# Memory stage of a two-layer graph network: the weighted sums of gathered rows as 64x64 diagonal blocks in the four quadrants of TensorE

### What is the reference?

```python
q = (x @ Wq + bq).reshape(-1, 8, 128)            # x: the normed rows; 8 heads
s1 = einsum('bhc,hnc->bhn', q[..., :64], keys[:, 0])   # 256 keys for each half
s2 = einsum('bhc,hnc->bhn', q[..., 64:], keys[:, 1])
# top 8 of each half, the 64 sums of pairs, top 8 of those: scores, indices
w_d = w_down[indices]                            # (N, 8, 8, 512)
w_u = w_up[indices]
inner = einsum('bd,bhkd->bhk', x, w_d)
vals = relu(inner) * softmax(scores, axis=-1)
out = einsum('bhk,bhkd->bd', vals, w_u)          # added to x
```

### Which lines change?

Each slot's 128x128 diagonal is cut into its two 64x64 blocks that are not zero. `diag` keeps only 64 columns: row p has its number in column p mod 64 (`eye2`, the sum of the identity's halves, is scaled in place of the identity). A slot is now two matmuls, of partitions 0 to 63 and of 64 to 127. Even picks write to the PSUM partitions that they read, odd picks to the other half, so two picks that follow each other use the four quadrants of the array. The row half `i` writes bank `i` of `acc`, which has two banks now. At a tile's end ScalarE copies the four quarters to `sums` in SBUF, so that partitions fit (`keep_sums`), and VectorE adds both planes of `sums` to x, in the next tile's first pair. PSUM has no bank left, so `psT` becomes the first bank of `psH`.

```diff
-        diag = sb("diag", [P, 2 * TOPK, P])
+        eye2 = sb("eye2", [P, HALF])
+        diag = sb("diag", [P, 2 * TOPK, HALF])
+        sums = sb("sums", [P, 2, D])
...
-        psT, psQ, psS, acc, psH = ps("psT", [P, D]), ps("psQ", [P, 2, D]), ps("psS", [P, 2, D]), ps("acc", [P, D]), ps("psH", [P, 2, D])
+        psQ, psS, acc, psH = ps("psQ", [P, 2, D]), ps("psS", [P, 2, D]), ps("acc", [P, 2, D]), ps("psH", [P, 2, D])
+        psT = psH[:, 0, :]
...
         def add_memory(dve, t):
-            dve.wait_ge(s["slot_free"], (t + 1) * HEADS * TOPK)
-            dve.tensor_tensor(c.x[:, t, :], c.x[:, t, :], acc[:, :], ALU.add).then_inc(s["x2"], 1)
+            dve.wait_ge(s["summed"], 4 * (t + 1))
+            dve.tensor_tensor(c.x[:, t, :], c.x[:, t, :], sums[:, 0, :], ALU.add)
+            dve.drain()
+            dve.tensor_tensor(c.x[:, t, :], c.x[:, t, :], sums[:, 1, :], ALU.add).then_inc(s["x2"], 1)
...
                 use(dve, t, 2 * j + 1)
+                if j == 0 and t > 0:
+                    add_memory(dve, t - 1)
                 if j == 0 and t + 1 < NT:
                     next_rows(dve, t + 1)
...
-                if j == STEPS - 1:
-                    add_memory(dve, t)
-                    if t + 2 < NT:
-                        layer_sum(dve, t + 2)
+                if j == STEPS - 1 and t + 2 < NT:
+                    layer_sum(dve, t + 2)
+            add_memory(dve, NT - 1)
...
-                    act.activation(diag[:, h % 2 * TOPK + k, :], c.ident[:, :], ACT.Relu,
+                    act.activation(diag[:, h % 2 * TOPK + k, :], eye2[:, :], ACT.Relu,
...
+            def keep_sums(t):
+                act.wait_ge(s["slot_free"], (t + 1) * HEADS * TOPK)
+                if t:
+                    act.wait_ge(s["x2"], t)
+                for i in range(2):
+                    own, other = slice(HALF * i, HALF * i + HALF), slice(HALF - HALF * i, P - HALF * i)
+                    act.activation(sums[own, 0, :], acc[own, i, :], ACT.Copy).then_inc(s["summed"], 1)
+                    act.activation(sums[own, 1, :], acc[other, i, :], ACT.Copy).then_inc(s["summed"], 1)
...
-                if j == STEPS - 1 and t + 2 < NT:
-                    layer_root(t + 2)
+                if j == STEPS - 1:
+                    keep_sums(t)
+                    if t + 2 < NT:
+                        layer_root(t + 2)
...
             for k in range(TOPK):
                 nth = (t * HEADS + h) * TOPK + k
                 pe.wait_ge(s["diag"], nth + 1)
-                pe.matmul(acc[:, :], diag[:, h % 2 * TOPK + k, :], ring[:, nth % RING, D:2 * D],
-                          start=h + k == 0, stop=h * TOPK + k == HEADS * TOPK - 1).then_inc(s["slot_free"], 1)
+                for i in range(2):
+                    rows = slice(HALF * i, HALF * i + HALF)
+                    to = rows if k % 2 == 0 else slice(HALF - HALF * i, P - HALF * i)
+                    mm = pe.matmul(acc[to, i, :], diag[rows, h % 2 * TOPK + k, :], ring[rows, nth % RING, D:2 * D],
+                                   start=h == 0 and k < 2, stop=h == HEADS - 1 and k >= TOPK - 2)
+                mm.then_inc(s["slot_free"], 1)
...
                 if j == 0 and t > 0:
-                    pe.wait_ge(s["x2"], t)
+                    pe.wait_ge(s["summed"], 4 * t)
```

More of the change, by code:

```diff
@@ L481 @@
 RING = 16
+HALF = P // 2
 STEPS = HEADS // 2
@@ L510, in stage_layer0 @@
         inner, part, rtotal = sb("inner", [P, 2, TOPK]), sb("part", [P, 2, TOPK]), sb("rtotal", [P, 2])
-        psT, psQ, psS, acc, psH = ps("psT", [P, D]), ps("psQ", [P, 2, D]), ps("psS", [P, 2, D]), ps("acc", [P, D]), ps("psH", [P, 2, D])
-        names = ("w", "number0", "number", "share_in", "layer", "moments", "root", "x1", "moments1", "root1",
-                 "coming", "tr", "xT", "q", "qT", "score", "scored", "best", "found", "soft", "inner", "diag", "slot_free", "x2")
+        psQ, psS, acc, psH = ps("psQ", [P, 2, D]), ps("psS", [P, 2, D]), ps("acc", [P, 2, D]), ps("psH", [P, 2, D])
+        psT = psH[:, 0, :]
+        names = ("w", "number0", "number", "share_in", "layer", "moments", "root", "x1", "moments1", "root1", "eye2",
+                 "coming", "tr", "xT", "q", "qT", "score", "scored", "best", "found", "soft", "inner", "diag", "slot_free",
+                 "summed", "x2")
         s = {n: c.sem("m_" + n) for n in names}
@@ L646, in _ @@
         def _(dve):
+            dve.tensor_tensor(eye2[:, :], c.ident[:, 0:HALF], c.ident[:, HALF:P], ALU.add).then_inc(s["eye2"], 1)
             layer_sum(dve, 0)
@@ L703, in turned_rows @@
                 act.wait_ge(s["tr"], u + 1)
-                act.activation(xT[:, :, :], psT[:, :].rearrange("p (k n) -> p k n", k=KC), ACT.Copy).then_inc(s["xT"], 1)
+                act.activation(xT[:, :, :], psT.rearrange("p (k n) -> p k n", k=KC), ACT.Copy).then_inc(s["xT"], 1)
             def diagonals(t, h):
@@ L708, in diagonals @@
                     act.wait_ge(s["inner"], (t * HEADS + h) * TOPK + k + 1)
-                    act.activation(diag[:, h % 2 * TOPK + k, :], c.ident[:, :], ACT.Relu,
+                    act.activation(diag[:, h % 2 * TOPK + k, :], eye2[:, :], ACT.Relu,
                                    scale=inner[:, h % 2, k:k + 1]).then_inc(s["diag"], 1)
+            def keep_sums(t):
[6 more added lines that the diff above has]
+                    act.activation(sums[own, 1, :], acc[other, i, :], ACT.Copy).then_inc(s["summed"], 1)
+            act.wait_ge(s["eye2"], 1)
             layer_root(0)
```

### What does the profiler show before the change?

The page is one execution under the profiler, slowest core; times in us unless marked ns, Lnnn a source line. Parts: engine busy times, 40 slices in busy tenths (PEclk is TensorE's granted clock), DMA queues, the critical chain, the costliest instruction groups (busy, mean ns, idle before and its releaser), DMA issues. The chain is left out here.

```text
span 2438.2 us, 29083 instructions
## 1 busy us (share of the span) xinstructions
PE 2120.5 (87%) x8808; PEld 1251.0 (51%) x8809; DVE 1400.6 (57%) x3974; ACT 767.4 (31%) x1872; POOL 776.3 (32%) x862
## 2 busy tenths in 40 slices
PE   8988889989989889999879898699999875999992
PEld 4344444444444444444334453488888543777771
DVE  5883277886877878879754054378878531100002
ACT  2023122332332323323321220277777310222220
POOL 0000076666667666667710000011111003111113
PEclk9998999999999999999989898899999975999996
DMA  4012199999999999999960081634522132232434
GB/s 144 5 65 91 61 374 369 344 359 382 338 366 370 347 362 361 368 358 387 401 231 0 16 264 60 187 102 123 146 85 76 36 117 82 104 107 103 172 108 135
DMA packets 149312, 494.26 MB, mean 203 GB/s; under 512 B 21428, under 2 KB 22100, under 8 KB 149072
## 3 DMA queue, kind: packets, MB, share of 16 engines
q0 software_dynamic: 100720, 358.29, 39.7%
q1 hardware_dynamic: 48480, 134.63, 16.6%
HBM read 452.91 MB, written 39.94 MB: 202 GB/s over the span
## 5 line engine op out<-in xcount | busy, mean ns | idle before, releaser
L542 POOL DMA_INDIRECT m_ring<-in_table,m_rows_at x640 | 643.9, 1006 | 323.0 <-PE m_acc L787 156.5
L787 PE MATMUL m_acc<-m_ring,m_diag 128*128 128x512 f32 x1280 | 605.3, 626 | 88.0 <-ACT m_diag L709 86.6
L787 PEld LDWEIGHTS m_acc<-m_ring,m_diag 128*128 128x128 f32 x1280 | 248.9, 199 | 414.8 <-issue 272.7
L602 DVE CUSTOM_DVE_ANT_0 m_ring<-m_ring,m_coming,m_part 128x512 f32<-128x512 f32 x640 | 441.1, 750 | 31.9 <-DMA m_ring<-in_table,m_rows_at 21.8
L709 ACT ACTIVATE m_diag<-ident,m_inner 128x128 f32<-128x128 f32 x640 | 218.7, 394 | 102.8 <-DVE m_inner L602 102.1
L1816 PEld LDWEIGHTS e_psU<-e_rowsT,x_w 128*128 128x128 f32 x1472 | 170.6, 195 | 14.0 <-issue 14.0
L1816 PE MATMUL e_psU<-e_rowsT,x_w 128*128 128x128 f32 x1472 | 171.1, 278 | 2.7 <-DMA x_w<-in_we 1.6
L686 ACT ACTIVATE m_qz<-m_psQ,m_bq 128x128 f32<-128x128 f32 x80 | 29.2, 366 | 455.7 <-PE m_psQ L763 455.6
L1326 DVE TENSOR_TENSOR a_pT<-a_psT,a_pT 128x512 fp32r<-128x512 f32 (+1 forms) x240 | 140.1, 599 | 40.2 <-ACT a_pT L1361 38.0
L1825 PE MATMUL e_psY<-x_w,e_hT 128*128 128x512 f32 x368 | 161.7, 593 | 0.0
L1361 ACT ACTIVATE a_pT<-a_psT 128x512 fp32r<-128x512 f32 (+1 forms) x240 | 122.6, 528 | 97.0 <-PE a_psT L1260 97.0
(11 more groups left out here) (316 smaller groups left out, 2752.4 us busy)
## 6 DMA issues: line engine op xcount, KB each, us to landing
x_w<-in_we SPq DMA_DIRECT2D x16, 2048.0 KB, 11.2
xnT<-edge_log_counts SPq DMA_DIRECT2D x40, 640.0 KB, 4.0
m_ring<-in_table,m_rows_at POOLq DMA_INDIRECT x640, 6.2
qk_parts<-p_parts SPq DMA_DIRECT2D x32, 320.0 KB, 4.3
a_k<-qk_parts SPq DMA_DIRECT2D x32, 320.0 KB, 9.5
edge_shares<-shareT SPq DMA_DIRECT2D x10, 640.0 KB, 3.0
m_share<-edge_shares SPq DMA_DIRECT2D x10, 640.0 KB, 7.2
edge_log_counts<-p_log_cnt SPq DMA_DIRECT2D x10, 640.0 KB, 6.1
```

The source lines that it names most:

```text
L542: pool.indirect_dma_start(ring[:, slot, :], None, ins["table"], bass.IndirectOffsetOnAxis(rows_at[:, h, k:k + 1], 0)).then_inc(s_land[slot ...
L602: dve.tensor_tensor_reduce(ring[:, slot, 0:D], ring[:, slot, 0:D], coming[:, t % 2, :], part[:, b, k:k + 1], 0.0, ALU.mult, ALU.add, inner ...
L787: pe.matmul(acc[:, :], diag[:, h % 2 * TOPK + k, :], ring[:, nth % RING, D:2 * D], start=h + k == 0, stop=h * TOPK + k == HEADS * TOPK - 1 ...
```

### How long did it take before?

| | |
|---|---|
| median of 3 runs | 2433.98 us (2432.14 to 2443.15) |
| span of the profiled execution | 2438.2 us |
| TensorE, VectorE, ScalarE, POOL busy | 87%, 57%, 31%, 32% of the span |
| memory stage: first gather to last | 301.7 to 1231.0 us |

### What happened to the run time?

The edit saved 3.2% of the run time.

| | before | after |
|---|---|---|
| median of 4 runs each, us | 2437.22 (2432.14 to 2443.15) | 2359.64 (2356.99 to 2360.11) |
| span of the profiled execution, us | 2438.2 | 2357.9 |
| ratio, 95% interval | | 0.9681 [0.9658, 0.9704] |

A forecast was written before the change was run, and what follows sets the result against it. TensorE was taken as the bound, with the gather next at 85.5 us a tile. Gains of 59.4, 6.5 and 4.6 less 3.2 made 67.3 us off 2438.2, 2370.9; 4.2 off for the median gave 2367 us, range 2348 to 2435.

The forecast's parts named there:

- The bound and the price of a slot: Accumulation in the memory stage: TensorE is the bound; four quadrants at once cut a slot from 0.86 to 0.43 us.
- The tiles: Node tiles 1 to 6 fall from 95.4 to 85.5 us, 59.4 us less; tile 7 gains 6.5, tiles 8 and 9 nothing.
- One of its supports: Tile 8 before, with 10 us less for TensorE, takes 84.7 us; used as a test of the gather limit.
- Tile 0: First node tile of the memory stage: falls from 90.1 to 85.5 us, 4.6 us less.
- The last tile: After the last slot nothing hides ScalarE's copies and VectorE's second add: 3.2 us more.
- The sum: Whole kernel: 59.4 + 6.5 + 4.6 - 3.2 = 67.3 us less than 2438.2, 2370.9 us; 2367 us as median.
- Signs: Expected in the profile: tiles at 84 to 87 us, POOL's TensorE waits under 5, 385 to 405 GB/s, clock near 0.96.
- A: Rival: DMA engines are full already, rates stay at 375 GB/s, a tile takes 91.2 us; 2411 us, chance 0.12.
- B: Rival: quadrants take turns or start in program order, 0.86 us a slot; 10 us less, 2424 us, chance 0.11.
- C: Rival: quadrants take turns and small tiles' weight loads aren't hidden, 1.05 us a slot; 2532 us, chance 0.09.
- D: Rival: more TensorE idle time lowers the granted clock; decides where its mean falls to 0.60; chance 0.06.
- 12 more changes of shape: TensorE alternating matmul shapes: 0.09 us a change, 1.1 us a tile, hidden as long as TensorE isn't the bound.

The follow-up runs named there:

- in a burst: The change, but TensorE starts a head only when all its 8 diagonals are there, so passes show their own rate; 2426.3 us (one run).
- the loads of `share`: `share` loaded four times instead of once: on the change 2398.38 us, on the kernel before 2434.18 us.
- first burst run with two quadrants: The change with all picks in the two diagonal quadrants, TensorE starting a head when its 8 diagonals are there; 3170.6 us, 2532.05 us when repeated.
- the kernel before with more loads: The kernel before, with `share` loaded four times into the same place instead of once; 2434.18 us, ratio 0.9998.

### Why was the prediction right?

**The bound and the price of a slot.** Right. The forecast took the pace of a pass from ten of them before the tile's end:

```profile
785.59 4.46 PE L787 MATMUL m_acc<-m_ring,m_diag 128*128 128x512 f32 x10
```

Two quadrants at once give the old time, and four give 0.44 us a slot in a burst. The pace of a head is VectorE's, as forecast; it is 0.67 us, since products start that far apart, and not the 0.750 that one of them lasts.

**The tiles.** 85.5 us was forecast for tiles 1 to 6, and 85.4 came: 59.9 us gained where the sum had 59.4. Tile 7 has 7.3 for 6.5. Two limits were named, 83.8 by POOL's issue and 85.3 by the best slice's 401 GB/s; the loads of `share` show that it is the second.

One of its supports was no test, and that it agreed is luck. Tile 8 before ran at 369 GB/s, and POOL still waited for TensorE in it:

```profile
POOL m_ring L542 <- PE m_acc L787: 12.5, 20, 5.4
```

It lived on rows fetched ahead: by the starts of the gathers POOL was 12 slots ahead of the tile at its start and 5 at its end. After the change it is 6 and then 5. So tiles 8 and 9 took 82.9 and 83.3 us before, counted by last passes, less than the new pace, and they cost 2.0 us at 84.1 each where the sum had 0. That the stock explains these 2.0 us is an argument, not a test.

**Tile 0: the term that was mis-sized.** The step "Tile 0: 90.1 - 85.5 = 4.6" measured 13.1 us. It took a tile's time at the DMA rate for one in which that rate did not apply from the start: the gathers begin 17 us ahead of the stage's first product (319.3), and 14 are issued by then. The timeline of POOL after:

```profile
302.07 1.14 POOL L547 DMA_INDIRECT m_ring<-in_table,m_rows_at  x1 [35.61 <-DVE m_rows_at L589]
```

From the first product at 319.3 to the last pass at 394.6 the tile has 75.3 us. Counted from the first gather the sum would have been closer: 639 steps of the forecast's own 85.5 / 64 = 1.336 us from 302.1 on put the last gather at 1155.7, 75.3 us ahead of the 1231.0 of before, where the tiles of the sum had 70.5. It started at 1152.8, 78.2 us ahead, and the last pass came 78.3 us earlier.

**The last tile.** 3.2 us more were forecast for copies and second add, and 3.2 came, from the chain that the timeline shows:

```profile
1160.82 0.59 ACT L728 ACTIVATE m_sums<-m_acc 64x512 f32<-64x512 f32 x1 [1.18 <-PE m_acc L818]
...
1162.67 0.59 ACT L729 ACTIVATE m_sums<-m_acc 64x512 f32<-64x512 f32 x1
1163.29 0.69 DVE L612 TENSOR_TENSOR x_rows<-x_rows,m_sums 128x512 f32<-128x512 f32 x1 [4.03 <-ACT m_sums L729]
1164.06 0.69 DVE L614 TENSOR_TENSOR x_rows<-x_rows,m_sums 128x512 f32<-128x512 f32 x1
```

A copy of 64 rows costs 0.59 us, as the one of 128 rows.

**The sum.** 67.3 us were forecast between the two profiled executions and 80.3 came. Of the 13.0 us between them tile 0 has 8.5, tiles 1 to 7 1.3, tiles 8 and 9 -2.0, and 5.2 lie behind the stage, where the change does nothing. The forecast of 2367 us lies only 7 us off all the same, and that is luck: its last step took 4.2 us off the span for the median, while the median after lies 1.7 us over the profiled span (2359.64 against 2357.9). These 5.9 us hid part of the 13.0.

**Signs.** The scores' waits and the add's are gone, the rate is 396 to 407 GB/s in tiles 1 to 8, both as said. VectorE waits for landings in tile 5, but for 2.4 us only. POOL's waits for TensorE are 7.8 us in tile 5, not under 5, and cost nothing: landings, not issues, set the tile. The granted clock is 0.92 in the stage, not 0.96.

**The rivals.** *A* needed rates that stay at 375 GB/s and fell by the 400 that the stage holds over 841 us, with one core at work; but its mechanism, DMA engines that are full (a share of 1.01 over the stage), is what bounds the tile one step further on. *B* did not occur, and its price was wrong as well: with slots at 0.86 us it credited 24 us to an add that holds nobody, and came to 2424. Both picks in the diagonal quadrants, its case by pace, gave 2436, and the late add on the kernel before gave nothing. *C* needed loads that show: with two quadrants and four loads a slot, of 0.133 us each, the pace stays at 0.43 us a pass group, so they are hidden. *D* had the sign right and the size far off: a granted clock of 0.92 in the stage for the 0.60 that it needed. The 1.1 us a tile for 12 more changes of shape can't be seen: with the diagonal quadrants alone TensorE is the bound, changes shape as often, and tiles 1 to 6 take 94.6 us on average, where they took 95.4.

### What carries over to other kernels?

When an engine is the bound, ask of each wait behind it whether it goes or is handed to the next instruction in the queue; only what the bound engine itself does less of is gained. Read the room behind it from a tile in which that engine has less to do, but only where the engines behind it hardly wait for it any more (here tile 9; in tile 8 POOL still waited, and the tile lived on rows fetched ahead). Check by adding bytes or work to the engine that you take for the next bound, on both kernels. A prefetch that starts ahead of the stage moves the clock of a bandwidth bound: count from the first transfer, not from the first tile.

### What was not expected of the hardware?

- Four fp32 passes of 64x64 in four quadrants start within 21 ns and run at the 0.43 us a group that one 128x128 pass has.
- Changing between full, half and quarter shapes five times a pair has no price that a tile shows (94.6 us on average with the diagonal quadrants, 95.4 before).
- One core held 400 GB/s over the stage with row gathers of 0.5 MB, at a DMA share of 1.01.
- In the first burst run with two quadrants the granted clock was low from the start and stayed so (window of 982 us: busy times, then clock, DMA share, GB/s), and the same kernel had 0.927 when it was run again. One of the ten executions of the kernel before with more loads had 0.643 too, and took 3254 us. What sets it is open.

```profile
17.80:1000.00 982.20, 897.24 (x2679) 336.06 (x2684) 493.06 (x1549) 176.39 (x511) 271.74 (x276) 0.64 0.47 166
```
